# A CIN tower: one of layer 2's whole units is split, its units are dealt in a new order, and ring slots go round robin

**Trace summary.** How to read it: one execution, slowest core, us unless ns; L and a number is a source line. 1 busy time by engine, 2 the same in 40 slices (tenths; PEclk the granted TensorE clock), 3 DMA queues, 4 the chain that set the end, 5 groups by cost and what they waited for, 6 DMA issues and landing times.

```text
span 676.0 us, 6408 instructions
## 1 busy us (share of the span) xinstructions
PE 605.4 (90%) x2028; PEld 383.8 (57%) x2028; DVE 547.0 (81%) x512; ACT 348.9 (52%) x400; POOL 539.8 (80%) x341
## 2 busy tenths in 40 slices
PE   0157709999999999999999999999999999999998
PEld 0033406666666666665666666655666666666653
DVE  2335555989999999989898989889999999999920
ACT  4123324656564746455565656474646555564412
POOL 6777519999999999989999999989999867676520
PEclk9987868999999999999999999999999999999999
DMA  6589974867868594949496867949494949390200
GB/s 223 128 193 206 211 154 111 248 189 199 237 182 255 148 283 111 254 110 284 122 262 175 242 195 189 245 133 300 121 269 129 297 125 272 129 273 1 67 1 0
DMA packets 58984, 122.96 MB, mean 182 GB/s; under 512 B 39243, under 2 KB 42315, under 8 KB 46582
## 3 DMA queue, kind: packets, MB, share of 16 engines
q1 hardware_dynamic: 52850, 117.63, 63.0%
q0 software_dynamic: 5120, 1.29, 1.7%
q10 hardware_dynamic: 980, 3.63, 1.5%
HBM read 120.58 MB, written 1.94 MB: 181 GB/s over the span
## 4 chain that ended last, share of the span: by engine, by line
PE 51%; DMA 14%; DVE 13%; issue 9%; POOL 9%; SPq 3%; ACT 1%; ACTq 0%; POOLq 0%
PE acc L773 48%; DMA pair_x<-x_scratch 13%; POOL looked_up L380 5%; DVE z L701 5%; POOL z_lo L392 3%; DVE z_lo L710 3%; DVE whole L701 3%; DVE zp L701 2%; SPq L478 1%; PE acc L838 1%; SPq L466 1%; SPq L469 1%; ACT z_hi L582 1%; DMA looked_up<-in_table,rows_now 1%; DVE sums L717 0%
## 5 line engine op out<-in xcount | busy, mean ns | idle before, releaser
L392 POOL TENSOR_TENSOR z_lo<-z,z_hi 128x1024 fp32r<-128x1024 f32 (+1 forms) x160 | 383.1, 2396 | 53.1 <-ACT z_hi L582 48.2
L773 PE MATMUL acc<-whole,w_whole 128*128 128x512 f32 (+1 forms) x544 | 252.5, 599 | 0.0
L582 ACT ACTIVATE z_hi<-z 128x1024 fp32r<-128x1024 f32 (+1 forms) x160 | 169.4, 1059 | 154.3 <-DVE z L701 93.9
L773 PE MATMUL acc<-z_hi,w_hi 128*128 128x512 f32 (+1 forms) x480 | 191.7, 481 | 37.5 <-ACT z_hi L582 37.5
L773 PE MATMUL acc<-z_lo,w_hi 128*128 128x512 f32 (+1 forms) x480 | 154.8, 404 | 30.9 <-POOL z_lo L392 25.3
L380 POOL DMA_INDIRECT looked_up<-in_table,rows_now x160 | 153.6, 960 | 31.5 <-issue 25.3
L701 DVE TENSOR_TENSOR whole<-field_x,hidden 128x1024 f32<-128x1024 f32 x128 | 155.5, 1216 | 18.3 <-DMA field_x<-x_scratch 10.4
L701 DVE TENSOR_TENSOR z<-field_x,hidden 128x1024 f32<-128x1024 f32 x128 | 155.4, 1214 | 3.7 <-issue 2.0
L773 PEld LDWEIGHTS acc<-whole,w_whole 128*128 128x128 f32 (+1 forms) x544 | 104.0, 191 | 93.5 <-issue 85.6
L773 PE MATMUL acc<-z_hi,w_lo 128*128 128x512 f32 (+1 forms) x480 | 151.8, 398 | 0.0
L773 PEld LDWEIGHTS acc<-z_hi,w_hi 128*128 128x128 f32 (+1 forms) x480 | 92.1, 193 | 98.1 <-issue 74.6
(11 more groups left out here) (39 smaller groups left out, 71.3 us busy)
## 6 DMA issues: line engine op xcount, KB each, us to landing
field_x<-x_scratch SPq DMA_DIRECT2D x80, 512.0 KB, 5.8
field_x<-x_scratch SPq DMA_DIRECT2D x160, 256.0 KB, 6.6
pair_x<-x_scratch SPq DMA_DIRECT2D x16, 1170.0 KB
pair_x<-x_scratch SPq DMA_DIRECT2D x16, 468.0 KB
pair_x<-x_scratch SPq DMA_DIRECT2D x16, 234.0 KB
field_x<-in_w ACTq DMA_DIRECT2D x2, 1280.0 KB, 9.5
looked_up<-in_table,rows_now POOLq DMA_INDIRECT x160, 5.8
x_scratch<-looked_up SPq DMA_DIRECT2D x32, 40.0 KB, 11.8
```

Of the source, the lines that this page charges most:

```text
L392: nc.gpsimd.tensor_tensor(z_lo[at, LO.slot(s, unit), 0:unit.n], z[at, Z.slot(s, unit), 0:unit.n], z_hi[at, HI.slot(s, unit), 0:unit.n].bit ...
L582: nc.scalar.activation(z_hi[at, slot, 0:unit.n], src, ACT.Copy).then_inc(hi_ready, 1)
L773: done = nc.tensor.matmul(dst, w[at, k], v[at, k], start=start and k == 0, stop=stop and k == unit.n - 1)
```

**Timings so far.**

- median of three runs: 672.39 us
- profiled execution, its span: 677.83 us, 676.0 us
- PE busy, of 75 us, from 300 to 375 us: 73.43 us
- DVE busy in the same stretch: 69.97 us
- POOL busy in the same stretch: 69.47 us
- ACT busy in the same stretch: 43.23 us
- DMA share, granted TensorE clock there: 0.72, 1.00

**Task.**

```python
x = e                                    # (512, 39, 16), looked up by ids
h = x
for i, (W, b) in enumerate(layers):      # 39*39, 39*64, 39*64 rows, 128 columns
    z = einsum('bfd,bgd->bfgd', x, h)
    cur = relu(einsum('bfgd,fgl->bld', z, W) + b)
    h, direct = cur[:, :64], cur[:, 64:] # the last layer: direct = cur
    outs.append(direct)
z = concatenate(outs, axis=1).sum(-1)
y = relu(relu([z, dense_ctx] @ W_top1 + b1) @ W_top2 + b2) @ W_top3
```

**Modification.** In layer 2, which had four whole units, four S and two D, there are now three whole, four S and three D, in the order DSNDSNSDSN in place of NSDSNSDSNN. The tables of ring slots are replaced by the index modulo the number of slots, and a slot's former user is the one that many places back; numbers of slots stay. The branches for steps that are not constants go, and every step was a constant already.

```diff
-KINDS = {1: "SNDSNSDSNN", 0: "SDSN", 2: "NSDSNSDSNN"}
+KINDS = {1: "SNDSNSDSNN", 0: "SDSN", 2: "DSNDSNSDSN"}
...
-        assert 2 * self.per_step % slots == 0
         for step in range(-1, CHUNKS + 1):
             for u in in_order(step, kinds):
...
-                if 1 <= step < CHUNKS - 2:
-                    slot = (step % 2 * self.per_step + self.members.index(u)) % slots
-                else:
-                    slot = min(range(slots), key=lambda i: newest.get(i, 0))
-                self.slots[step, u.place] = slot
-                self.freed_by[step, u.place] = newest.get(slot, 0)
-                n += 1
-                newest[slot] = n
+                if 0 <= step + AHEAD_OF_STEP[u.layer] < CHUNKS:
+                    self.index[step, u.place] = n
+                    self.slots[step, u.place] = n % slots
+                    n += 1
...
     def free(self, step, u):
 
-        return self._at(self.freed_by, step, u)
+        return max(0, self.index[step, u.place] - self.slot_count + 1)
...
         def before_step(s, unit):
 
-            if s.static:
-                return WHOLE.done(s.c - 1, unit)
-            return WHOLE.done(s.key, unit) - WHOLE.per_step
+            return WHOLE.done(s.c - 1, unit)
```

More of the change, by code:

```diff
@@ L121, in __init__ @@
         self.members = [u for u in UNITS if u.kind in kinds]
-        self.per_step, self.slots = len(self.members), {}
-        self.index, self.freed_by = {}, {}
-        newest = {}
+        self.slot_count, self.slots = slots, {}
+        self.index = {}
         n = 0
-        assert 2 * self.per_step % slots == 0
         for step in range(-1, CHUNKS + 1):
             for u in in_order(step, kinds):
-                if not 0 <= step + AHEAD_OF_STEP[u.layer] < CHUNKS:
-                    continue
-                self.index[step, u.place] = n
-                if 1 <= step < CHUNKS - 2:
-                    slot = (step % 2 * self.per_step + self.members.index(u)) % slots
-                else:
-                    slot = min(range(slots), key=lambda i: newest.get(i, 0))
-                self.slots[step, u.place] = slot
-                self.freed_by[step, u.place] = newest.get(slot, 0)
-                n += 1
-                newest[slot] = n
-    def slot(self, s, u):
[L143 to L153, removed]
+                if 0 <= step + AHEAD_OF_STEP[u.layer] < CHUNKS:
+                    self.index[step, u.place] = n
+                    self.slots[step, u.place] = n % slots
+                    n += 1
+    def slot(self, s, u):
+        return self.slots[s.c, u.place]
     def done(self, step, u):
-        return self._at(self.index, step, u) + 1
+        return self.index[step, u.place] + 1
     def free(self, step, u):
-        return self._at(self.freed_by, step, u)
+        return max(0, self.index[step, u.place] - self.slot_count + 1)
     def must_wait(self, s, u):
-        return not s.static or self.free(s.c, u) > 0
+        return self.free(s.c, u) > 0
 PART = 2
```

**Effect.** New time over old: 1.063, so slower.

The changed kernel takes 718.53 us, median of six runs (713.02 to 719.78), against 676.76 us for the kernel before in the same runs: a ratio of 1.063, with a 95% interval from 1.056 to 1.071. Executions of one kernel fall into shorter and longer ones, up to 3.5% apart here, so medians are of all runs but every ratio is of the runs within 1.5% of a kernel's shortest.

The account below looks back on a forecast made before the run. Two about equal limits were taken to set a step: nearly full TensorE and the loop through the transfers. Of up to 5.8 us saved on TensorE, half, 3 us, was counted, giving 669.5 us, within 664 to 678 us in 8 of 10 cases.

Parts of the forecast that it names:

- TensorE saves 0.36 us a step, 5.8 us in all: Layer 2 on TensorE: a split unit takes 1.36 us, a whole one 1.72 us; over 16 steps at most 5.8 us, 0.9%.
- DVE's extra low parts cost 19 us of its time: One more low part a step on DVE, about 1.2 us, over 16 steps 19 us in all.
- Each load of pair_x is waited for, and that wait takes the extra work up: DVE at layer 0: waits for pair_x of 1.1 us a step were to be used up by a later arrival.
- The loads of field_x and pair_x are issued after as many DVE operations as before: Transfer loop: the last new low part comes after layer 2's last product, so the loop's length was to stay unchanged.
- The way to the other side: DVE's extra 1.2 us not covered, single PSUM slot, later loads: step 0.8 us longer, 685 us; slower by over 2%: 0.09.
- The rings change nothing in the steady steps: Ring slots: the ring change was to leave the slots of the steady steps in the same turn.

**Why the prediction was wrong.**

The forecast was a small gain, 669.5 us in place of 672.4 us, and the kernel became slower: 718.5 us against 676.8 us, a ratio of 1.063 (1.056 to 1.071).

**The main cause.** A split unit now stands at the head of layer 2, one of kind D: ACT rounds its product to the high part, and DVE makes its low part. ACT finishes layer 1 (adds the bias and takes the relu) only behind that rounding, and the rounding has to wait for DVE's product; in the step shown ACT lay idle 2.77 us ahead of it, 1.90 us for the product and 0.87 us for a slot that TensorE had to give back. DVE's sum over layer 1's direct part waits for that finish, 28.7 us in ten waits from 200 to 600 us against 6.8 us in five before. So DVE makes the rest of layer 2's products later, and the load of pair_x behind the last of them, the input of layer 0 in the next step, is issued later. The stretch of DVE that leads to this load, from layer 0's D product to layer 2's last product, has 17 operations in either kernel; it grew from 18.96 to 21.72 us in a mean of ten steps, by 2.76 us, 2.57 us of it idle time. The step grew by 2.85 us, from 36.28 to 39.13; the ten steps read are 28.5 us of the 41.8 us between the spans of the two profiles. The D unit's low part stands behind the sum as well, and TensorE's matmuls waited 16.8 us for DVE's low parts from 200 to 600 us, where the profile before lists no such wait.

Four other kernels bear this out. Exchanging two letters of the old order, so that a D stands at the head and there are still only two, took 719.8 us, ratio 1.066, as much as the whole loss; its granted clock was 0.97 from 200 to 560 us, and its steps at clock 1.00 were 2.5 us longer than before. Moving DVE's sum behind the low part gave 690.5 us and a step of 37.42 us; finishing layer 1 ahead of the rounding gave 694.9 us and 38.16 us. Both together gave one run of 672.9 us and three of 684.3 to 685.7, beside 667.3 to 672.8 and 680.9 to 685.5 for the kernel before: 0.2 to 0.3% above it.

The Trainium skill states in "PSUM — Partial Sum Buffer", section "Engine vs sequencer instructions", that ScalarE, VectorE and GpSimd work their queues strictly in the order of issue. The trace agrees: with the D unit's high part ready at 312.5 us, DVE began its low part only at 316.18 us, behind the sum at 314.45 us, which waited for ACT until then, and a product at 315.05 us.

Point by point:

- *TensorE saves 0.36 us a step, 5.8 us in all.* The size holds for the operations: a split unit that did not wait took 1.37 us after the change too. It was not seen in the time, as TensorE's idle time from 200 to 560 us rose from 5.3 to 24.2 us of 360 us (its busy time fell from 354.71 to 335.85 us).
- *DVE's extra low parts cost 19 us of its time.* Right: its busy time went from 547.0 to 566.4 us. That work was not the main loss, as the kernel with a D at the head and no extra low part is as slow (719.8 us).
- *Each load of pair_x is waited for, and that wait takes the extra work up.* Not each: DVE waited in seven of some eleven steps from 200 to 600 us. And the wait was not used up: it was 12.6 us before and 10.9 us after, while the whole step grew.
- *The loads of field_x and pair_x are issued after as many DVE operations as before, so the transfer loop is neither shortened nor lengthened.* This is the step that failed. The count is right, 17 operations in both kernels, but the loop's stretch of DVE became 2.76 us longer in each step. The prediction took each operation for its own duration and put the waits between them at nothing: the finish of layer 1 and its sum are placed by the number of the unit, not by its kind, and with a D as first unit a product and a high part came ahead of the finish. DVE lay idle 1.9 to 4.2 us a step ahead of the sum, and all but the first part of field_x (reloaded for layer 1 of the very next step, by the kernel's text, and not for the one after it) and all of pair_x are loaded behind that wait.
- *The way to the other side: the single PSUM slot makes DVE wait for ACT more often and moves the loads back, 685 us.* The loads did move back, and DVE did wait for ACT, but at the sum and not at the slot, and the step grew by 2.85 us and not by the 0.8 us named there.
- *The rings change nothing in the steady steps.* Right: with the rings alone the kernel took 671.4 us, ratio 0.998 (0.993 to 1.003).

**What stays open.** With both moves the step is still 0.42 us longer than before in the one profile taken (36.70 against 36.28 us, where single steps of the kernel before ranged from 35.7 to 37.6), although TensorE has 0.36 us less to do. DVE is busy 34.92 us of a step there against 33.72 us before, by the third D unit's low part; whether that is the reason, and where TensorE's saving would go in a kernel free of these waits, was not settled. The one other order with three D units, with a whole unit at the head, took 727.4 us, as two neighbouring S units and a late finish of layer 0 made TensorE wait 31.6 us for POOL from 200 to 600 us. Open too is why, with the finish alone moved ahead, a transfer of pair_x took up to 20.23 us, against up to 16.33 before, while DVE's stretch was back at 18.98 us. And how the 2.85 us divide between the loop through the transfers and the low parts that come late to TensorE was not measured: after the change DVE still waited for pair_x seven times from 200 to 600 us, but the chain that ended last has one transfer of pair_x in that time, in place of five before, and runs mostly through TensorE (30%) and POOL's low parts (20%).

**What to carry to other kernels.**

When units of different kinds change places, list for every engine what now stands ahead of each operation that others wait for: a finish or a sum that is placed by a unit's number can slip behind a wait that the unit's new kind brings. Sums of durations say what an engine could save; whether it does is decided by the waits in its queue, and those of three engines met here in one unit. If a unit must come first, move the finish ahead of it and the sum behind its low part, both: each move alone left 2.4 and 3.1%, both together 0.2 to 0.3% in the few runs made.

**What was not expected.**

No operation became slower: POOL's low part took 2396 ns before and 2394 ns after, DVE's 1219 and 1215 ns, ACT's rounding from PSUM 1026 ns both times. A step of 36.28 us held 33.72 us of work on DVE and 2.56 us of idle time; one of 39.13 us holds 34.92 and 4.21 us. So 1.2 us more of work on DVE, the third low part, and 1.65 us more of waiting make up the 2.85 us, though TensorE had less to do.
